# Token projections in three fp32r passes, warm-up in fp32r, first loads and bias windows reordered

## The chip, the cores and the metric

The kernel runs on one Trainium2 chip, on all 8 of its cores (two dies of four). Each core does 4 of the 32 batches with every weight; the cores do not talk to each other. The time is the device time of the slowest core, in microseconds (us). A core has TensorE (matmul; PE in the profile, PEld its weight loads), VectorE (DVE), ScalarE (ACT), GpSimd (POOL) and SyncE (SP), which here only issues transfers. Each engine works through its own list of instructions in order and waits on semaphores.

## What is computed

One audio tower of depth 1, all in float32: a token projection with a readout row, one attention block with a relative-position bias, and a gated feed-forward block whose weights are integers.

```python
# X: [32, 256, 256]; the first token of each batch is its "readout"
readout, other = X[:, :1, :], X[:, 1:, :]
h = gelu(other @ W1 + readout @ W2 + b)                 # [32, 255, 256], exact gelu
# attention: 16 heads of 64
q, k, v = split(layernorm(h) @ qkv_w.T)
scores = q @ k.T * 64 ** -0.5 + emb_weight[rel_buckets]  # a bias for each head and distance
h = h + softmax(scores) @ v @ o_w.T
# feed-forward, hidden 768, weights int32 scaled by 1/127
n = layernorm(h)
h = h + (silu(n @ wg.T) * (n @ wu.T)) @ wd.T
```

## The kernel before

Every engine's program is written out by hand. Most matmuls are in fp32r, a form of fp32 with fewer bits that TensorE takes in one pass. To keep precision, each operand is split in a high half (the value rounded to fp32r) and a low half (the value less the high half), and `split_mm` multiplies hi*hi, hi*lo and lo*hi into one sum. ScalarE makes the high halves and VectorE or GpSimd the low ones.

Weights are loaded whole by SP in ten loads, numbered in the order in which they are built: 0 wqk (queries, first 512 columns), 1 wqk (keys, first 512), 2 wv (first 512), 3 and 4 wqk (the other halves of queries and keys), 5 wv (the other half), 6 wo, 7 wg, 8 wu, 9 wd. Loads 0 to 5 have 512 KB each, 6 has 1024 KB, 7 to 9 have 768 KB each. They are split in 22 pieces: loads 0 to 5 give pieces 0 to 11 (two each), load 6 gives 12 to 15, loads 7 to 9 give 16 to 21. The integer ones (16 to 21) get their high half from GpSimd: `INT_HI_EARLY = (16, 17)` ahead of the steps, and `INT_HI_AT = {0: (18,), 1: (19,), ...}` at the end of the step of that number. On ScalarE pieces 6 to 9 stand ahead of `gelu(3)`, piece 10 is in step 0, and 11 and 12 are in step 1.

The front: TensorE warms up with 8 fp32 matmuls of 128 columns, computes the readout row (`readouts`, L472 and L473), and then `tokens(batch)` for four batches of two tiles of 128 rows. A tile is two fp32 matmuls (L482) of the loaded columns `xt` with `w1`, and one that adds the readout row (L486); an fp32 matmul leaves two records in the trace. Between them stands the one-hot matmul (L766), which builds the bias of each head by distance. VectorE negates it, ScalarE stores it to DRAM (`bias_rows`, 32 KB), and SP, which waits for that store (`rel_stored`), then loads eight windows of it, one for each pair of heads (384 KB each, `load_bias`), which fill the table `bias`.

The steps: `step(G)` for G = 0 to 35, eight pairs of heads for each of four batches, staggered. For pair G, TensorE computes the scores in step G (L534) and transposes the probabilities in step G + 1 (L551, `probs_transposed`; for pair 0 ahead of the scores of pair 1). VectorE adds the bias and takes the maximum (L1046), ScalarE takes the exponential (L834), VectorE the inverse of the sum (L1060), and GpSimd multiplies by it (L394, `normalise_probs`), in step G + 1 and so after the casts of step G. The matmuls with v (L563), the projection with wo, and the feed-forward of the batch before are woven into the same steps.

## Time and profile before

| | |
|---|---|
| median of 3 runs | 277.12 us (274.14 to 277.42) |
| profiled execution, span of the slowest core (core 6) | 271.4 us |
| spans of all cores | 264.1 to 271.4 us |
| profiled span against the median | 5.7 us less; a span runs from a core's first instruction to its last, and a time has also what lies around it |
| TensorE matmul busy | 251.4 us (93%) |
| VectorE, ScalarE, GpSimd busy | 76%, 66%, 56% |

The profiled execution is one execution, and only its span is known, not its device time. Busy shares are means over the whole span; the digits of the page's slices show how they change with time. The trace can be read for each core by itself.

### The profile page before, as it was taken

What the parts mean: (1) busy time and instruction counts of PE and PEld (TensorE: products, weight loads), DVE (VectorE), ACT (ScalarE), POOL (GpSimd) and SP (SyncE); (2) the same over time, 40 slices, a digit from 0 to 9 for tenths busy, and PEclk for the clock granted to TensorE, in tenths of its full rate; (3) what the DMA queues carried; (4) which work ended last, traced back from release to release, by engine and by line L of the source; (5) the groups of instructions that cost most, each with busy time, mean ns of one, the idle gap of its engine ahead of it and who ended that gap; (6) DMA issues with size and microseconds to landing.
All of it is one profiled execution on the core that took longest, in us unless ns stands there. A gap on an engine that the chain in (4) does not pass through costs nothing.

```text
span 271.4 us, 6160 instructions; the slowest of 8 cores (264.1 to 271.4 us)
## 1 busy us (share of the span) xinstructions
PE 251.4 (93%) x2258; PEld 221.9 (82%) x2258; DVE 207.6 (76%) x630; ACT 180.4 (66%) x497; POOL 152.8 (56%) x190
## 2 busy tenths in 40 slices
PE   8799998986789979999999999999999999888893
PEld 5445776976788879899999998999999999778793
DVE  0070467889978999988977999989778999877561
ACT  2132487777896887778876667788775778884060
POOL 3011212679677746996665469957546676573142
PEclk9655599999999999999999999999999999999999
DMA  5895999200000000000000000000001000000001
GB/s 132 230 308 166 247 249 271 82 0 0 2 0 4 1 4 2 0 2 1 2 0 2 17 26 4 0 2 0 2 0 42 1 4 2 0 4 0 20 21 43
DMA packets 8938, 12.85 MB, mean 47 GB/s; under 512 B 925, under 2 KB 6346, under 8 KB 8906
## 3 DMA queue, kind: packets, MB, share of 16 engines
q1 hardware_dynamic: 8504, 12.32, 16.4%
q8 instruction: 20, 0.33, 0.5%
q10 hardware_dynamic: 402, 0.11, 0.3%
q14 instruction: 12, 0.10, 0.1%
HBM read 11.34 MB, written 1.08 MB: 46 GB/s over the span
## 4 chain that ended last, share of the span: by engine, by line
PE 63%; DVE 15%; ACT 11%; issue 5%; DMA 2%; POOL 1%; SPq 0%; POOLq 0%; DVEq 0%; ACTq 0%
PE ps L464 35%; PE ps L563 7%; PE ps L534 7%; ACT prob L834 6%; PE ps L482 5%; PE ps L551 4%; DVE prob L1046 4%; PE ps L486 3%; DMA w<-tok_w 2%; DVE pT L1054 2%; DVE qk L1022 2%; PE ps L499 1%; ACT qk L820 1%; DVE heads L1082 1%; DVE heads L1084 1%
## 5 line engine op out<-in xcount | busy, mean ns | idle before, releaser
L394 POOL TENSOR_TENSOR prob<-prob,inv 128x510 f32<-128x510 f32 x63 | 64.3, 1039 | 48.1 <-DVE inv L1060 47.9
L834 ACT ACTIVATE prob<-prob,neg_top 128x255 f32<-128x255 f32 x128 | 63.5, 500 | 6.5 <-DVE neg_top L1046 6.4
L841 ACT ACTIVATE pT<-ps 128x512 fp32r<-128x512 f32 x64 | 34.8, 596 | 31.0 <-PE ps L551 31.0
L1046 DVE CUSTOM_DVE_ANT_0 prob<-ps,bias 128x255 f32<-128x255 f32 x128 | 47.3, 419 | 5.0 <-PE ps L534 4.1
L464 PE MATMUL ps<-xnT,wqk_hi 128*128 128x256 f32 x256 | 49.2, 291 | 0.6 <-DVE qk L1022 0.6
L563 PE MATMUL ps<-pT,v 128*128 128x256 f32 x256 | 39.1, 289 | 8.6 <-DVE pT L1054 8.4
L563 PEld LDWEIGHTS ps<-pT,v 128*128 128x128 f32 x256 | 33.8, 189 | 11.6 <-DVE pT L1054 10.2
L464 PEld LDWEIGHTS ps<-xnT,wqk_hi 128*128 128x128 f32 x256 | 40.2, 192 | 3.1 <-DVE qk L1022 1.0
L1054 DVE TENSOR_TENSOR pT<-ps,pT 128x512 fp32r<-128x512 f32 x64 | 41.6, 683 | 0.1
L464 PE MATMUL ps<-xnT,wqk_lo 128*128 128x256 f32 x128 | 36.3, 283 | 0.0
L534 PE MATMUL ps<-qk 64*128 64x256 f32 x384 | 31.4, 296 | 0.0
L464 PE MATMUL ps<-wo_hi,oT 128*128 128x256 f32 x128 | 28.1, 282 | 0.8 <-DVE oT L1074 0.8
L534 PEld LDWEIGHTS ps<-qk 64*128 64x128 f32 x384 | 24.7, 185 | 4.4 <-issue 0.3
L1022 DVE TENSOR_TENSOR qk<-ps,qk 128x512 fp32r<-128x512 f32 x32 | 21.8, 682 | 4.8 <-ACT qk L820 4.8
L464 PEld LDWEIGHTS ps<-xnT,wqk_lo 128*128 128x128 f32 x128 | 24.6, 192 | 0.0
L464 PE MATMUL ps<-wv_hi,xnT 128*128 128x512 f32 x64 | 23.6, 409 | 1.0 <-DVE wv_lo L980 0.7
L834 ACT ACTIVATION_READ_ACCUMULATOR prob<-prob,neg_top 128x1 f32 x128 | 24.4, 190 | 0.0
L402 POOL TENSOR_TENSOR oT<-heads,oT 128x256 fp32r<-128x256 f32 x31 | 22.9, 740 | 2.5
L464 PEld LDWEIGHTS ps<-wo_hi,oT 128*128 128x128 f32 x128 | 22.0, 189 | 1.1 <-DVE oT L1074 1.0
L846 ACT ACTIVATE moved<-ps 128x512 f32<-128x512 f32 x32 | 19.1, 597 | 5.0 <-PE ps L563 4.3
L551 PE MATMUL ps<-ident,prob 64*128 64x64 f32 x512 | 21.3, 222 | 0.4 <-POOL prob L394 0.4
L820 ACT ACTIVATE qk<-ps 128x512 fp32r<-128x512 f32 x32 | 18.8, 588 | 2.9 <-PE ps L464 2.9
(106 smaller groups left out, 473.4 us busy)
## 6 DMA issues: line engine op xcount, KB each, us to landing
bias<-bias_rows SPq DMA_DIRECT2D x8, 384.0 KB, 12.2
wqk_raw<-w_qk SPq DMA_DIRECT2D x4, 512.0 KB, 11.1
xt<-x_cols SPq DMA_DIRECT2D x4, 256.0 KB, 9.4
wv_raw<-w_v SPq DMA_DIRECT2D x2, 512.0 KB, 12.4
wo_raw<-w_o SPq DMA_DIRECT2D x1, 1024.0 KB, 12.0
wg_raw<-w_gate SPq DMA_DIRECT2D x1, 768.0 KB, 14.2
wu_raw<-w_up SPq DMA_DIRECT2D x1, 768.0 KB, 8.0
wd_raw<-w_down SPq DMA_DIRECT2D x1, 768.0 KB, 15.1
```

The costliest lines, as they stand in the source:

```text
L394: pool.tensor_tensor(pr, pr, by, ALU.mult).then_inc(prob_done, 1)
L402: pool.tensor_tensor(oT[:, g % 2, 1, :], heads[:], oT[:, g % 2, 0, :].bitcast(F32), ALU.subtract).then_inc(o_lo, 1)
L464: mm = pe.matmul(dst, lhs(a, k), rhs(b, k), start=(start and n == 0), stop=(stop and n == last), skip_group_check=skip)
L534: mm = pe.matmul(ps[:, bank_s[hh], t * T:(t + 1) * T], qk[r, g % 2, a, t * P:(t + 1) * P], qk[r, g % 2, b, T:2 * T], start=(n == 0), stop= ...
L551: mm = pe.transpose(ps[:, bank_t[half], c:c + DH], prob[r, g % 2, hh, t, k * P:(k + 1) * P], ident[r, r])
L563: mm = pe.matmul(ps[:, bank_a, hh * T:(hh + 1) * T], v[:, k, g, hh * P:(hh + 1) * P], pT[:, hh, b, k, :], start=(b == 0 and k == 0 and hh ...
L820: act.activation(qk[:, g % 2, 0], ps[:, bank_qk, :], ACT.Copy).then_inc(qk_hi, 1)
L834: ex = act.activation(pr, pr, ACT.Exp, bias=neg_top[:, g % 2, hh, t:t + 1], scale=-1.0, accum_out=total[:, g % 2, hh, t:t + 1])
L841: act.activation(transposed(0, half), transposed_in(half), ACT.Copy).then_inc(pT_hi, 1)
L1022: dve.tensor_tensor(qk[:, g % 2, 1], ps[:, bank_qk, :], qk[:, g % 2, 0].bitcast(F32), ALU.subtract).then_inc(qk_lo, 1)
L1046: ins = dve.tensor_tensor_reduce(prob[:, g % 2, hh, t, 0:S], ps[:, bank_s[hh], t * T:t * T + S], falling(2 * g + hh, WINDOW - 1 - b0), 1.0 ...
L1054: dve.tensor_tensor(transposed(1, half), transposed_in(half), transposed(0, half).bitcast(F32), ALU.subtract).then_inc(pT_lo, 1)
```

## The change

It has four parts. (1) Token tiles are computed by `split_mm` from high and low halves of `xt` and `w1`, with new buffers `x_hi`, `x_lo`, `w1_hi`, `w1_lo`; ScalarE makes `w1_hi`, VectorE `w1_lo`, GpSimd `x_hi` of all batches and `x_lo` of batches 1 to 3, VectorE `x_lo` of batch 0. (2) The readout row is kept as a high half in rows 0 to 3 and a low half in rows 32 to 35 of `r_rows`, and added by one fp32r matmul with `pick`. (3) The warm-up is 44 fp32r matmuls of 256 columns, and further warm matmuls (`keep_warm`) stand between the token tiles. The one-hot matmul comes ahead of the readouts. (4) SP's list of loads has another order, ScalarE's small loads too, and several pieces of weights move on ScalarE and VectorE.

```diff
-        WARM_UP = 8
+        WARM_UP = 44
...
+                sp.dma_start(w1[:], tok_w[0:D, :].rearrange("(k p) n -> p k n", p=P)).then_inc(w1_in, 16)
+                load_x(0)
                 sp.dma_start(w2[:], tok_w[D:2 * D, :].rearrange("(k p) n -> p k n", p=P)).then_inc(r_in, 16)
-                load_x(0)
-                sp.dma_start(w1[:], tok_w[0:D, :].rearrange("(k p) n -> p k n", p=P)).then_inc(w1_in, 16)
+                load_x(1)
                 load_weights(0)
-                load_x(1)
                 load_weights(1)
+                load_x(2)
                 load_x(3)
-                load_x(2)
-                load_weights(4)
                 load_weights(2)
-                load_weights(3)
-                load_weights(5)
-                load_weights(7)
                 sp.wait_ge(rel_stored, 16)
                 load_bias(0)
+                load_weights(3)
+                load_weights(4)
+                load_bias(1)
+                load_weights(6)
+                load_bias(2)
+                load_weights(5)
+                load_bias(3)
+                load_weights(7)
+                load_bias(4)
                 load_weights(8)
-                load_weights(6)
-                load_bias(1)
+                load_bias(5)
                 load_weights(9)
-                load_bias(2)
-                for g in range(3, PAIRS):
-                    load_bias(g)
+                load_bias(6)
+                load_bias(7)
...
+                def x_high(batch):
+                    pool.wait_ge(x_in[batch], 16)
+                    if batch >= X_BUFFERS:
+                        pool.wait_ge(tok_mm, count(TT, batch - X_BUFFERS, TT - 1))
+                    for t in range(TT):
+                        pool.tensor_copy(x_hi[:, batch % X_BUFFERS, t, :], xt[:, batch, t, :]
+                                         ).then_inc(x_split_hi[batch], 1)
...
+                x_high(0)
+                x_high(1)
+                x_low(1)
                 layer_rstd(0, 0)
+                for batch in range(2, B):
+                    x_high(batch)
+                    x_low(batch)
                 for n in INT_HI_EARLY:
                     integer_high(n)
...
-                def tokens(batch, tiles=range(TT)):
-                    pe.wait_ge(x_in[batch], 16)
-                    for t in tiles:
+                def tokens(batch):
+                    if batch == 0:
+                        pe.wait_ge(w1_split_lo, 1)
+                    at = batch % X_BUFFERS
+                    for t in range(TT):
                         dst = ps[:, tok_bank(batch, t), t * D:(t + 1) * D]
-                        for k in range(KD):
-                            pe.matmul(dst, xt[:, batch, t, k * P:(k + 1) * P], w1[:, k, :],
-                                      start=(k == 0), stop=False)
+                        pe.wait_ge(x_split_lo[batch], t + 1)
+                        split_mm(dst, lambda a, k: (x_hi, x_lo)[a][:, at, t, k * P:(k + 1) * P],
+                                 lambda b, k: (w1_hi, w1_lo)[b][:, k, :], range(KD), stop=False)
                         if batch == 0 and t == 0:
-                            pe.wait_ge(r_out, 1)
-                        pe.matmul(dst, ident[0:B, batch:batch + 1].broadcast_to([B, P]), r_sb[:],
+                            pe.wait_ge(r_lo, 1)
+                            pe.wait_ge(picked, 2)
+                        pe.matmul(dst, pick[:, batch:batch + 1].broadcast_to([P, P]), r_rows[:],
                                   start=False, stop=True).then_inc(tok_mm, 1)
...
+                def keep_warm(n, width=D):
+                    for _ in range(n):
+                        pe.matmul(ps[:, bank_qk, 0:width], warm[:, 0:P], warm[:, 0:width],
+                                  start=True, stop=True)
...
                 pe.wait_ge(warm_set, 1)
-                for _ in range(WARM_UP):
-                    pe.matmul(ps[:, bank_qk, 0:P], warm[:], warm[:], start=True, stop=True)
-                pe.wait_ge(r_in, 48)
-                pe.wait_ge(consts, 5)
-                readouts()
-                pe.wait_ge(w1_in, 16)
-                tokens(0)
+                keep_warm(WARM_UP)
                 pe.wait_ge(hot_in, 32)
                 pe.matmul(ps[0:H, bank_s[0], 0:REL], emb_sb[:], hot_sb[:], start=True, stop=True
                           ).then_inc(rel_mm, 1)
+                pe.wait_ge(r_in, 48)
+                pe.wait_ge(consts, 9)
+                readouts()
+                keep_warm(6)
+                tokens(0)
+                keep_warm(8, P)
                 tokens(1)
-                tokens(2, [0])
+                keep_warm(8)
+                keep_warm(8, DH)
                 norm_transposed(0, 0)
-                tokens(2, [1])
+                keep_warm(4)
+                tokens(2)
                 queries_keys(0, 0)
                 tokens(3)
...
+                act.dma_start(emb_sb[:], emb).then_inc(hot_in, 16)
+                act.dma_start(hot_sb[:], one_hot).then_inc(hot_in, 16)
                 act.dma_start(rt[:], readout.rearrange("(k p) n -> p k n", p=P)).then_inc(r_in, 16)
                 act.dma_start(b_row[:], tok_b.rearrange("(a n) -> a n", a=1)).then_inc(r_in, 16)
-                act.dma_start(hot_sb[:], one_hot).then_inc(hot_in, 16)
-                act.dma_start(emb_sb[:], emb).then_inc(hot_in, 16)
                 act.wait_ge(consts, 3)
                 act.activation(table[:, 0:1], table[:, 1:2], ACT.Gelu).then_inc(table_set, 1)
+                w1_high()
+                act.wait_ge(rel_out, 1)
+                act.dma_start(rel_dram[:, 0:REL], rel_sb).then_inc(rel_stored, 16)
+                readouts_high()
+                gelu(0)
                 piece_high(0)
                 piece_high(1)
-                gelu(0)
                 piece_high(2)
-                act.wait_ge(rel_out, 1)
-                act.dma_start(rel_dram[:, 0:REL], rel_sb).then_inc(rel_stored, 16)
                 piece_high(3)
                 gelu(1)
-                piece_high(4)
                 norm_hi(0, 0)
                 gelu(2)
+                queries_keys_hi(0, 0)
+                piece_high(4)
                 piece_high(5)
-                queries_keys_hi(0, 0)
                 for n in HI_BEFORE_GELU:
                     piece_high(n)
                 gelu(3)
...
+                dve.tensor_copy(pick[0:B, :], ident[0:B, 0:B]).then_inc(picked, 1)
...
+                dve.wait_ge(w1_split_hi, 1)
+                dve.tensor_tensor(w1_lo[:], w1[:], w1_hi[:].bitcast(F32), ALU.subtract
+                                  ).then_inc(w1_split_lo, 1)
+                x_low(0, 0)
+                dve.wait_ge(r_hi, 1)
+                dve.tensor_tensor(r_rows[R_LO:R_LO + B, :], ps[0:B, bank_t[0], 0:D],
+                                  r_rows[0:B, :].bitcast(F32), ALU.subtract).then_inc(r_lo, 1)
+                x_low(0, 1)
                 layer_sums(0, 0, gelu_done)
                 layer_var(0, 0)
+                piece_low(0)
+                normalise(0, 0)
```

## Rows read from the trace of the kernel before

**Rows 1.** The page, 40 equal slices of 6.8 us, in tenths

```profile
PEclk9655599999999999999999999999999999999999
DMA  5895999200000000000000000000001000000001
```

**Rows 2.** Timeline, TensorE, core 6: start, duration, engine, line, [idle before]

```profile
8.45 1.60 PE L482 MATMUL ps<-w,xt 128*128 128x256 f32 x4 [1.77 <-DMA w<-tok_w]
...
19.24 2.08 PE L482 MATMUL ps<-w,xt 128*128 128x256 f32 x4
...
22.40 2.08 PE L482 MATMUL ps<-w,xt 128*128 128x256 f32 x4
...
29.45 0.80 PE L464 MATMUL ps<-xnT,wqk_hi 128*128 128x256 f32 x2
...
32.18 1.37 PE L482 MATMUL ps<-w,xt 128*128 128x256 f32 x4
...
35.78 0.98 PE L534 MATMUL ps<-qk 64*128 64x256 f32 x12
```

**Rows 3.** Windows of 1 us, core 6: PE busy, clock, DMA, GB/s

```profile
9.00:10.00 1.00, 1.00 (x4) 0.50 0.90 182
...
32.00:33.00 1.00, 1.00 (x5) 0.57 0.92 249
```

**Rows 4.** Timeline, GpSimd, core 6

```profile
26.29 1.60 POOL L414 CAST wg_hi<-wg_raw 128x768 fp32r<-128x768 int32 x2 [7.00 <-DMA wg_raw<-w_gate]
32.92 0.83 POOL L414 CAST wu_hi<-wu_raw 128x768 fp32r<-128x768 int32 x1 [5.04 <-DMA wu_raw<-w_up]
39.33 1.04 POOL L394 TENSOR_TENSOR prob<-prob,inv 128x510 f32<-128x510 f32 x1 [5.58 <-DVE inv L1060]
40.79 1.04 POOL L394 TENSOR_TENSOR prob<-prob,inv 128x510 f32<-128x510 f32 x1 [0.42 <-DVE inv L1060]
```

**Rows 5.** Cores' spans and clock, and GpSimd's timeline of core 0

```profile
core 0: 264.1 us, clock 0.981
...
core 6: 271.4 us, clock 0.956
...
31.07 1.04 POOL L394 TENSOR_TENSOR prob<-prob,inv 128x510 f32<-128x510 f32 x1 [2.32 <-DVE inv L1060]
```

**Rows 6.** SP's queue: issues, issue of load 4 to its landing, bias windows

```profile
8.48 0.74 SPq L314 DMA_DIRECT2D wqk_raw<-w_qk  x1
...
24.41 0.37 SPq L320 DMA_DIRECT2D bias<-bias_rows  x1
...
wqk_raw<-w_qk SPq DMA_DIRECT2D x1, 512.0 KB, 9.1
...
L320 SPq DMA_DIRECT2D bias<-bias_rows x8: 371/1210/4603, 24.4 to 38.1; - x8
...
bias<-bias_rows SPq DMA_DIRECT2D x8, 384.0 KB, 12.2
```

**Rows 7.** ScalarE's queue: the store of the bias rows, and its landing

```profile
16.91 0.32 ACTq L948 DMA_DIRECT2D bias_rows<-moved  x1
...
bias_rows<-moved ACTq DMA_DIRECT2D x1, 31.9 KB, 7.5
```

**Rows 8.** Timeline, TensorE, core 6, steps 1 and 2

```profile
43.90 0.95 PE L534 MATMUL ps<-qk 64*128 64x256 f32 x12
...
45.55 0.48 PE L464 MATMUL ps<-wv_hi,xnT 128*128 128x512 f32 x1 [0.69 <-DVE wv_lo L980]
...
51.69 0.66 PE L551 MATMUL ps<-ident,prob 64*128 64x64 f32 x16
```

**Rows 9.** Timeline, ScalarE, core 6: weight pieces, gelu of batch 3, first exponential

```profile
32.91 2.18 ACT L790 ACTIVATE wqk_hi<-wqk_raw 128x512 fp32r<-128x512 f32 x4
...
35.89 0.66 ACT L806 ACTIVATE xt<-ps 128x256 f32<-128x256 f32 x2 [0.81 <-PE ps L486]
...
37.98 0.49 ACT L834 ACTIVATE prob<-prob,neg_top 128x255 f32<-128x255 f32 x1
```

More of the change, by code:

```diff
@@ L47 @@
 WINDOW = T + P
+X_BUFFERS = 2
+R_LO = 32
 PARTS = ((0, 0), (0, 1), (1, 0))
@@ L131, in tower_kernel @@
             hot_sb = sb("hot_sb", [BUCKETS, REL], F32, early)
-            r_sb = sb("r_sb", [B, D], F32, early)
             b_row = sb("b_row", [1, D], F32, early)
@@ L136, in tower_kernel @@
             ones_row = sb("ones_row", [1, P], F32, early)
-            warm = sb("warm", [P, P], F32, early)
+            warm = sb("warm", [P, D], F32R, early)
+            w1_hi = sb("w1_hi", [P, KD, D], F32R, early)
+            w1_lo = sb("w1_lo", [P, KD, D], F32R, early)
+            r_rows = sb("r_rows", [P, D], F32R, early)
+            pick = sb("pick", [P, B], F32R, early)
             ones_col = sb("ones_col", [P, 1], F32, early)
@@ L141, in tower_kernel @@
             lo_sum = sb("lo_sum", [1, 1], F32, early)
+            with ExitStack() as until_tokens:
+                x_hi = sb("x_hi", [P, X_BUFFERS, TT, KD * P], F32R, until_tokens)
+                x_lo = sb("x_lo", [P, X_BUFFERS, TT, KD * P], F32R, until_tokens)
             squares = sb("squares", [P, F], F32, early)
@@ L221, in tower_kernel @@
         r_mm = sem("r_mm")
-        r_out = sem("r_out")
+        r_hi, r_lo = sem("r_hi"), sem("r_lo")
+        picked = sem("picked")
+        w1_split_hi, w1_split_lo = sem("w1_split_hi"), sem("w1_split_lo")
+        x_split_hi = [sem(f"x_split_hi{batch}") for batch in range(B)]
+        x_split_lo = [sem(f"x_split_lo{batch}") for batch in range(B)]
         bias_in = [sem(f"bias_in{g}") for g in range(PAIRS)]
@@ L366, in _, with x_low @@
                 pool.memset(prob[:], 0.0).then_inc(consts, 1)
-                pool.wait_ge(consts, 7)
+                pool.memset(r_rows[:].bitcast(F32), 0.0).then_inc(consts, 1)
+                pool.memset(pick[:].bitcast(F32), 0.0).then_inc(consts, 1)
+                pool.wait_ge(consts, 9)
+                def x_high(batch):
[5 more added lines that the diff above has]
+                                         ).then_inc(x_split_hi[batch], 1)
+                def x_low(batch):
+                    for t in range(TT):
+                        pool.wait_ge(x_split_hi[batch], t + 1)
+                        pool.tensor_tensor(x_lo[:, batch % X_BUFFERS, t, :], xt[:, batch, t, :],
+                                           x_hi[:, batch % X_BUFFERS, t, :].bitcast(F32), ALU.subtract
+                                           ).then_inc(x_split_lo[batch], 1)
                 def piece_low(n):
@@ L983, in piece_low, with x_low @@
                                                  ALU.subtract).then_inc(piece_lo, 1)
+                def x_low(batch, t):
+                    dve.wait_ge(x_split_hi[batch], t + 1)
+                    dve.tensor_tensor(x_lo[:, batch, t, :], xt[:, batch, t, :],
+                                      x_hi[:, batch, t, :].bitcast(F32), ALU.subtract
+                                      ).then_inc(x_split_lo[batch], 1)
                 def layer_sums(n, batch, ready):
@@ L1204, in any_low_half @@
                     dve.tensor_scalar(ffn_has_lo[:], lo_sum[:], 0.0, None, ALU.is_gt).then_inc(lo_reduced, 1)
-                dve.memset(warm[:], 1.0).then_inc(warm_set, 1)
-                dve.wait_ge(r_mm, 1)
-                dve.tensor_copy(r_sb[:], ps[0:B, bank_t[0], 0:D]).then_inc(r_out, 1)
-                piece_low(0)
-                piece_low(1)
+                dve.memset(warm[:].bitcast(F32), 1.0).then_inc(warm_set, 1)
+                dve.wait_ge(consts, 9)
+                dve.tensor_copy(pick[0:B, :], ident[0:B, 0:B]).then_inc(picked, 1)
+                dve.tensor_copy(pick[R_LO:R_LO + B, :], ident[R_LO:R_LO + B, R_LO:R_LO + B]
+                                ).then_inc(picked, 1)
                 dve.wait_ge(rel_mm, 1)
```

14 lines of the change are left out of this document (11 added, 3 removed).

## The prediction

> **What bounds the kernel now.** I read the slices of the page first [rows 1]: TensorE is shown at half clock for some 24 us near the start and at full clock after, and the DMA engines are busy until about 50 us and then idle. So the front, up to 50 us, is a stage of its own. The timeline of TensorE there [rows 2] shows it busy from 8.45 to 35.78 us. One token tile (four records of L482 and the readout row of L486) takes 22.40 - 19.24 = 3.16 us; there are eight, 25 us. After 32 us the last two take 35.78 - 32.18 = 3.60 us, 1.8 each. The windows [rows 3] put the fall to 0.50 (1.2 GHz) at about 9 us, after TensorE had been idle for 1.77 us [rows 2], and the return to 1.00 (2.4 GHz) in the window of 32 us, 3.1 us after the fp32r matmuls of L464 began at 29.45 us.
>
> Then I asked which instruction joins the front to the rest. It is GpSimd's first normalisation of probabilities (L394), at 39.33 us [rows 4]. From there to the end is 271.4 - 39.33 = 232.1 us on core 6 and 264.1 - 31.07 = 233.0 us on core 0 [rows 5]. Core 0, whose mean granted clock is the higher one, came there 8.3 us sooner and ended 7.3 us sooner. So a microsecond won or lost at that instruction is one at the end, unless the step behind it changes. What comes before it in program order on GpSimd is the point of this prediction: the casts of load 7 (wg, before the steps) and of half of load 8 (wu, in step 0). In the trace they start when their loads land, 26.3 and 32.9 us [rows 4]. They are 6.4 us early, so they cost nothing now.
>
> **Token projections.** A tile goes from two fp32 matmuls and an fp32 row to six fp32r matmuls and an fp32r row. Twelve fp32r matmuls of the same width took 32.18 - 29.45 = 2.73 us at half clock [rows 2], 0.23 each, so a tile takes 7 x 0.23 = 1.6 us there and about 0.8 us at full clock, against 3.16 and 1.8. The eight tiles fall from 25 to 28 us (as they ran) to 6.5, or 13 at half clock.
>
> **Warm-up.** 44 matmuls instead of 8: 44 x 0.23 = 10 us at half clock, 5 at full, and about 7.5 if the clock rises on the way. They cover the wait for w1, which landed at 8.4 us as third in the queue and now is first. Then come the one-hot matmul, the readouts, 34 further warm matmuls in five groups, the wide ones 0.12 us each at full clock, and the tokens between them. If the clock stays up, tokens(0) end near 12.5 us, the normalisation follows, and the scores of step 0 can start at about 22 us, instead of 35.78. The trace of before has no such stretch, so its bounds are 19 and 28 us. The value hardly matters, for the reason below.
>
> **Splits.** w1_high, w1_lo, x_high, x_low and the two halves of the readout row are 20 new instructions on ScalarE, VectorE and GpSimd, each 0.4 to 0.7 us by the rows of their like (0.62 a half piece, four in 2.18 us [rows 9]; GpSimd's are bounded by 1.04 [rows 4]). They stand on the path to tokens(0) with about 3 us and beside other work after it; on GpSimd they all come before load 7 lands. Cost at the end: nothing, as long as the next part holds.
>
> **Order of loads.** This decides. Before, SP's queue had loads 0 to 5 and 7 ahead of its wait for the bias table's store, and load 8 second after it. Now it has w1, x0, w2, x1, loads 0, 1, x2, x3, load 2, and then waits; behind the wait come bias 0, load 3, load 4, bias 1, load 6, bias 2, load 5, bias 3, load 7, bias 4, load 8. So everything GpSimd and ScalarE need for step 0, loads 3, 4, 5, 7 and 8, is queued behind a wait and behind five bias windows.
>
> When does the wait end? The store was issued at 16.91 us and landed 7.5 us later [rows 7], which is SP's next issue, 24.41 us [rows 6]. Now the one-hot matmul runs right after the warm-up, the store is issued at about 10 us, and lands at about 17 (15 if the queue it shares the engines with is shorter by then, 20 if the warm-up runs at half clock throughout). The 3072 KB queued before it were also the first 3072 KB before; they landed with load 4 at 8.48 + 9.1 = 17.6 us [rows 6]. That leaves the queue just empty, as it was at 24 to 26 us.
>
> How long to load 8? After the wait of before, bias 0 and load 8 (1152 KB) landed 32.9 - 24.4 = 8.5 us after it. The remaining 4480 KB, to the last bias window, landed at 38.1 + 12.2 = 50.3 us [rows 6], in 17.4 us: 257 KB/us. Now load 8 is the end of 384 x 5 + 512 x 3 + 1024 + 768 x 2 = 6016 KB behind the wait. It lands 8.5 + (6016 - 1152) / 257 = 27.4 us after it: at 44.4 us. Bounds: if the queue never runs empty, 17.6 + 6016 / 257 = 41.0; if the store lands at 20, 47.4.
>
> So the first L394 starts at 44.4 + 0.83 (the cast) = 45.2 us, instead of 39.33: a loss of 5.9. TensorE waits for it with its transposes of probabilities. Their second half needs both L394, 45.2 + 2.0 = 47.2 us, and they end at about 47.6. From their end (the scores' start) to the next transposes took 51.69 - 43.90 = 7.8 us [rows 8], of which 0.69 was a wait for a low half of wv that is now long ready: 7.1. That gives 54.7 instead of 51.69, so 2.9 of the 5.9 us come back, because the matmuls of that step were already in hand.
>
> But TensorE has then been nearly idle from about 25 to 46 us. It fell to half clock after 1.77 us of idleness before, and came back 3.1 us after the fp32r matmuls began; half of 3.1 is 1.6 us lost (bounds: nothing, and the whole 7.1 us again if it stays down through them). The page TensorE: Matmul & The Clock Gate of the Trainium skill (part 1, on what is actually happening) has the throttled clock as the default state, which activity releases; by that rule the warm-up's clock is bought in the wrong place, since the long idle stretch comes after it. By that rule the trace agrees: the fall at 9 us follows the idle stretch before 8.45 us [rows 2, 3].
>
> **Sum**, against the profiled execution's span: 271.4 + 5.9 - 2.9 + 1.6, rounded down for pieces of load 5 and 6 that ScalarE and VectorE now do while they wait (0.3): 275.7 us, +4.3. The median of the runs is 277.12, 5.7 more than the span; the span is the slowest core's, and I carry the difference over: 281.4 us.
>
> The page DMA: Bandwidth & Descriptors of the Trainium skill (section on issuing engines not being separate DMA queues) says that transfers of all issuing engines interleave on the same 16 engines. The 7.5 us of a 32 KB store [rows 7] agree; were the store free of the load queue, the wait would end before the queue is empty and cost nothing, which is the 41.0 above and 278 us.
>
> **Rivals.** (A) The queue doesn't gate, and the front gets its full gain. Then ScalarE sets the first L394: load 4 lands at about 17 + 8.5 + 1.0 = 26.5, then four pieces 2.18 us, gelu and table 37.98 - 35.89 = 2.1, and 1.35 from the exponential to L394 [rows 9, 4]: 32.1, that is 7.2 us sooner than before, 269.9 us. For it: the clock and TensorE's 13 us. Against: it needs 6016 KB between 17 and 31 us, 430 KB/us, and 257 is what was seen. (B) Slower by over 2%: the store lands late. If the emb table or the warm-up at half clock (10 us) puts the one-hot matmul at 11 to 13 us, the store is issued at 13 to 14 and lands at 20 to 21, load 8 at 48, and the end is 3.6 us later again: 285. It decides from a landing of load 8 past 45.6 us, since 2% is 5.5 us. (C) The loads run faster, as the GB/s of the first 20 us suggest, or TensorE keeps its clock: load 8 at 39 to 41 us, 276 to 278. (D) The projections aren't faster, since three passes and their splits take what four took: the sum stays as it is, as load 8 sets it; 281.
>
> **Numbers.** Forecast 0.42, D, which gives the same time, 0.03, C 0.17, B 0.28, A 0.06, and 0.04 for a small gain that none of them names. A measurement of this kernel can tell about 2% from no change, so: faster by over 2% (under 271.6) 0.07; within 2% 0.57; slower (over 282.7) 0.36, from B and the upper part of the forecast's own spread. The range reaches over C and most of B: 275 to 285.5.
>
> **What would show it.** Right: GpSimd's casts of the integer weights wait for wg and wu to about 40 and 44 us and the first L394 follows at once; TensorE is idle for over 10 us between 25 and 45 with the clock back at 0.50; scores of step 0 start before 25 us; the tiles take 0.8 us at full clock; the last step's interval is as before. Wrong: the first L394 waits for VectorE's inverse rather than for a load; load 8 lands before 40 us; or the span from the first L394 is not near 232 us.

## The result, and the profile after

The changed kernel took 282.29 us (median of 4 runs, 281.43 to 283.56), against 277.09 us for the kernel before (4 runs). The ratio is 1.030, with a 95% interval of 1.0205 to 1.040: slower. It stands above the quotient of the two medians, 1.019, because it compares only executions in the chip's faster state. In the three groups of runs below, the kernel before has medians of 274.3 to 275.8 us. The profiled execution took 281.43 us; its slowest core, core 5, has a span of 279.6 us, and the eight spans lie between 275.8 and 279.6.

The page of the changed kernel, slices of 7.0 us, answers to [rows 1]:

```profile
PEclk9999955599869999999999999999999999999999
...
DMA  5969999200000000000000010000000100000011
```

The half-clock stretch is nearly as long as before, some 20 us, but it has moved from the token tiles to the time from about 34 to 54 us. The DMA engines are busy to the same 50 us.

The timeline of TensorE on core 5 (start, duration, engine, line, operation; in brackets the idle time before it and what ended it) answers to [rows 2, 8]:

```profile
1.18 8.07 PE L538 MATMUL ps<-warm 128*128 128x256 f32 x44 [1.18 <-DVE warm L1272]
...
9.18 1.03 PE L807 MATMUL ps<-hot_sb,emb_sb 32*16 32x511 f32 x2
...
12.42 0.32 PE L502 MATMUL ps<-w_hi,x_hi 128*128 128x256 f32 x1
...
13.28 0.30 PE L502 MATMUL ps<-w_hi,x_hi 128*128 128x256 f32 x1
...
24.68 0.96 PE L581 MATMUL ps<-qk 64*128 64x256 f32 x12
...
33.56 0.50 PE L502 MATMUL ps<-xnT,wqk_hi 128*128 128x256 f32 x2 [3.38 <-DVE qk L1088]
...
48.54 0.69 PE L598 MATMUL ps<-ident,prob 64*128 64x64 f32 x8 [12.60 <-POOL prob L426]
...
49.44 0.69 PE L598 MATMUL ps<-ident,prob 64*128 64x64 f32 x8 [0.21 <-POOL prob L426]
...
49.89 1.63 PE L581 MATMUL ps<-qk 64*128 64x256 f32 x12
...
59.09 0.65 PE L598 MATMUL ps<-ident,prob 64*128 64x64 f32 x16
```

The reader is to see three things. The warm-up ends at 9.2 us, and a token tile takes 13.28 - 12.42 = 0.86 us instead of 1.8 to 3.16. The scores of step 0 start at 24.68 us, 11.1 us sooner than on core 6 of before. Then TensorE waits 12.60 us for the first normalised probabilities, until 48.54 us.

GpSimd's timeline on core 5 answers to [rows 4]:

```profile
42.33 1.59 POOL L446 CAST wg_hi<-wg_raw 128x768 fp32r<-128x768 int32 x2 [19.73 <-DMA wg_raw<-w_gate]
...
46.57 0.83 POOL L446 CAST wu_hi<-wu_raw 128x768 fp32r<-128x768 int32 x1 [2.65 <-DMA wu_raw<-w_up]
...
47.36 2.03 POOL L426 TENSOR_TENSOR prob<-prob,inv 128x510 f32<-128x510 f32 x2
```

The first L426 (L394 of before) starts 0.8 us after load 8 (wu) landed and follows the cast of it at once. It does not wait for VectorE's inverse, as it did before. It starts at 47.36 us instead of 39.33.

TensorE's granted clock on core 5, by windows (length, PE busy with its count of records, clock, DMA share, GB/s), answers to [rows 3]:

```profile
12.00:18.00 6.00, 6.00 (x54) 1.00 0.49 152
...
24.00:30.00 6.00, 5.93 (x43) 1.00 0.97 230
...
36.00:42.00 6.00, 0.00 (x0) 0.50 0.97 282
...
42.00:48.00 6.00, 0.00 (x0) 0.50 1.00 275
...
52.00:54.00 2.00, 2.00 (x6) 0.50 0.01 4
...
54.00:58.00 4.00, 4.00 (x26) 0.91 0.00 0
```

The clock is full through the token tiles, 0.50 while TensorE is idle, and 0.50 still for the first 6 us of work after that (48.54 to about 54.7 us; a mean of 0.91 in the 4 us from 54 means half clock for 0.7 us of them).

The chain that ended last (start, duration, what) has changed its nature between 10.95 and 47.4 us:

```profile
10.95 4.79 DMA bias_rows<-moved
...
15.75 0.38 SPq L332
...
30.22 16.30 DMA wu_raw<-w_up
...
46.57 0.83 POOL wu_hi L446
...
47.40 2.00 POOL prob L426 x2
```

It runs over the store of the bias rows, SP's own list of issues, and the transfer of load 8. Before, the same stretch ran over TensorE, ScalarE and VectorE.

### The profile page after: what moved, and what is told of

It is laid out like the page before. It is cut to its first block, busy times and chain, and to the rows that moved or that the text cites. A ratio compares the mean times of both kernels' runs of the same rounds, so it can differ in the third digit from the quotient of the medians.

```text
span 279.6 us, 6327 instructions; the slowest of 8 cores (275.8 to 279.6 us)
## 1 busy us (share of the span) xinstructions
PE 247.6 (89%) x2328; PEld 228.8 (82%) x2328; DVE 211.1 (75%) x635; ACT 181.1 (65%) x499; POOL 162.2 (58%) x206
## 4 chain that ended last, share of the span: by engine, by line
PE 51%; DVE 19%; ACT 8%; DMA 8%; issue 6%; SPq 5%; POOL 2%; POOLq 0%; DVEq 0%
PE ps L502 30%; PE ps L581 7%; PE ps L610 7%; DMA wu_raw<-w_up 6%; DVE prob L1112 5%; ACT prob L883 4%; PE ps L598 4%; DVE pT L1120 3%; PE ps L538 3%; SPq L326 3%; SPq L332 2%; DMA bias_rows<-moved 2%; DVE heads L1148 1%; DVE qk L1088 1%; DVE stats L1057 1%
## 5 line engine op out<-in xcount | busy, mean ns | idle before, releaser
L426 POOL TENSOR_TENSOR prob<-prob,inv 128x510 f32<-128x510 f32 x63 | 64.2, 1037 | 41.4 <-DVE inv L1126 41.1
L890 ACT ACTIVATE pT<-ps 128x512 fp32r<-128x512 f32 x64 | 34.8, 596 | 42.9 <-PE ps L598 42.9
L598 PE MATMUL ps<-ident,prob 64*128 64x64 f32 x512 | 22.4, 228 | 13.3 <-POOL prob L426 13.3
L581 PE MATMUL ps<-qk 64*128 64x256 f32 x384 | 32.7, 305 | 0.0
L598 PEld LDWEIGHTS ps<-ident,prob 64*128 64x128 f32 x512 | 20.7, 143 | 14.0 <-issue 12.9
L581 PEld LDWEIGHTS ps<-qk 64*128 64x128 f32 x384 | 25.9, 194 | 4.3 <-issue 0.2
L502 PE MATMUL ps<-wo_hi,oT 128*128 128x256 f32 x128 | 28.7, 286 | 0.8 <-DVE oT L1140 0.8
L502 PE MATMUL ps<-wv_hi,xnT 128*128 128x512 f32 x64 | 24.6, 425 | 0.4 <-DVE neg_top L1112 0.2
## 6 DMA issues: line engine op xcount, KB each, us to landing
wo_raw<-w_o SPq DMA_DIRECT2D x1, 1024.0 KB, 15.7
wd_raw<-w_down SPq DMA_DIRECT2D x1, 768.0 KB, 17.3
```

What stands on the lines that cost most here:

```text
L426: pool.tensor_tensor(pr, pr, by, ALU.mult).then_inc(prob_done, 1)
L502: mm = pe.matmul(dst, lhs(a, k), rhs(b, k), start=(start and n == 0), stop=(stop and n == last), skip_group_check=skip)
L581: mm = pe.matmul(ps[:, bank_s[hh], t * T:(t + 1) * T], qk[r, g % 2, a, t * P:(t + 1) * P], qk[r, g % 2, b, T:2 * T], start=(n == 0), stop= ...
L598: mm = pe.transpose(ps[:, bank_t[half], c:c + DH], prob[r, g % 2, hh, t, k * P:(k + 1) * P], ident[r, r])
L890: act.activation(transposed(0, half), transposed_in(half), ACT.Copy).then_inc(pT_hi, 1)
```

## The experiments

Twelve kernels ran, in three groups of four; those of a group shared a chip and the runs of the kernel before. "First L394" stands for GpSimd's first normalisation of probabilities whatever its line is, and "second transposes" for TensorE's transposes of the probabilities of pair 1. The ratios come from several executions of each kernel; the other columns, in us, are those of the profiled execution's eight cores (e8 is read by its time alone).

| kernel | ratio to before, 95% | load 8's cast starts | first L394 | slowest span |
|---|---|---|---|---|
| before | 1 | 27.5 to 32.9 | 31.1 to 39.3 | 271.4 |
| changed | 1.030 [1.021, 1.040] | 43.7 to 47.6 | 44.5 to 48.3 | 279.6 |
| e1 casts later | 0.989 [0.980, 0.998] | not ahead of it | 29.4 to 30.6 | 267.6 |
| e2 loads as before | 0.970 [0.965, 0.975] | 28.2 to 31.4 | 30.4 to 32.2 | 265.4 |
| e3 before, new loads | 1.037 [1.031, 1.044] | 44.1 to 52.1 | 44.9 to 52.9 | 285.3 |
| e4 two loads ahead of the wait | 1.013 [1.005, 1.020] | 40.4 to 44.1 | 41.1 to 44.9 | 275.6 |
| e5 110 warm in the idle stretch | 1.016 [1.011, 1.021] | 42.7 to 45.2 | 43.5 to 46.0 | 277.7 |
| e5b 70 warm in it | 1.023 [1.016, 1.030] | 42.4 to 47.5 | 43.2 to 48.3 | 278.6 |
| e6 loads and casts | 0.974 [0.965, 0.983] | not ahead of it | 29.4 to 32.8 | 266.8 |
| e7 loads, less warm-up | 0.982 [0.975, 0.990] | 28.5 to 31.7 | 30.7 to 33.2 | 266.8 |
| e8 before, casts later | 0.997 [0.991, 1.003] | not ahead of it | - | - |
| e9 loads, more warm-up | 0.971 [0.964, 0.978] | 28.1 to 31.9 | 30.4 to 32.6 | 265.5 |
| e10 before, warm-up alone | 0.972 [0.955, 0.988] | 30.1 to 32.9 | 31.6 to 33.7 | 266.1 |
| e11 all together | 0.970 [0.960, 0.979] | not ahead of it | 30.1 to 33.9 | 267.1 |

**The order of loads, undone and alone.** The changed kernel with SP's list behind x3 as it was:

```diff
-                load_weights(2)
-                sp.wait_ge(rel_stored, 16)
-                load_bias(0)
-                load_weights(3)
-                load_weights(4)
-                load_bias(1)
-                load_weights(6)
...
+                load_weights(4)
+                load_weights(2)
+                load_weights(3)
+                load_weights(5)
+                load_weights(7)
+                sp.wait_ge(rel_stored, 16)
+                load_bias(0)
+                load_weights(8)
+                load_weights(6)
+                load_bias(1)
+                load_weights(9)
+                load_bias(2)
...
```

> The changed kernel with SP's list behind x3 as it was: loads 4, 2, 3, 5, 7, then the wait, bias 0, loads 8, 6, bias 1, load 9, bias 2 to 7. Only the order of loads goes back, the fp32r projections and the warm-up stay. Queue theory: load 8 lands at about 31 us, the first L426 starts at 32 to 33 us and the span is 232.2 us more, 264.5 to 266, a ratio of 0.96 to 0.975 to the kernel before. Rival, the splits and added matmuls cost the time: ratio stays above 1.02. Rival, the clock in the idle stretch: it would fall by no more than 2 us.

It was 3.0% faster than the kernel before, where the changed kernel was 3.0% slower. No other engine's list differs. GpSimd's timeline of core 3:

```profile
26.45 2.62 POOL L446 CAST wg_hi<-wg_raw 128x768 fp32r<-128x768 int32 x2 [3.56 <-DMA wg_raw<-w_gate]
...
31.06 0.83 POOL L446 CAST wu_hi<-wu_raw 128x768 fp32r<-128x768 int32 x1 [1.99 <-DMA wu_raw<-w_up]
...
31.85 1.04 POOL L426 TENSOR_TENSOR prob<-prob,inv 128x510 f32<-128x510 f32 x1
```

Load 8 lands at 31 us and no longer at 46.5, and the first L394 comes 15 us sooner. The span is 265.4 - 31.85 = 233.6 us more, a little above the 232.2 I expected. On cores 3, 4 and 6 the first L394 still follows the cast of load 8 at once; on the other five it waits for VectorE's inverse, as before, so there load 8 no longer sets it.

The converse, the kernel before with nothing but the new list (its wait, loads and bias windows in the order of the change):

> The kernel before with nothing but SP's list in the new order: fp32 projections, 8 warm-up matmuls. Queue theory: the store of the bias rows is still issued at about 17 us and lands at 22 to 24, load 8 lands some 27 to 30 us after that, at 50 to 53 us, and the span is 51 to 54 plus 232.2, 283 to 286 us: slower than the changed kernel, ratio to the kernel before 1.035 to 1.06. Rival, the splits and added matmuls cost the time: ratio 1.00, as this kernel has none of them. Rival, only the clock: 1.00 to 1.01.

Measured 1.037, slowest span 285.3 us. GpSimd's timeline of core 6:

```profile
48.90 1.59 POOL L417 CAST wg_hi<-wg_raw 128x768 fp32r<-128x768 int32 x2 [26.34 <-DMA wg_raw<-w_gate]
...
52.13 0.83 POOL L417 CAST wu_hi<-wu_raw 128x768 fp32r<-128x768 int32 x1 [1.64 <-DMA wu_raw<-w_up]
...
52.92 2.03 POOL L397 TENSOR_TENSOR prob<-prob,inv 128x510 f32<-128x510 f32 x2
```

The store did not behave as expected. It was issued at 20.18 us and not at 17, and it took 1.6 us and not 5 to 7. By then SP's queue had been empty for over 3 us, as the window (TensorE busy, clock, DMA share, GB/s) shows:

```profile
bias_rows<-moved ACTq DMA_DIRECT2D x1, 31.9 KB, 1.6
...
17.00:20.00 3.00, 3.00 (x6) 1.00 0.00 0
```

The two misses nearly cancel, and the wait ends at 21.76 us, in the range expected. From there to load 8's landing it is 30.3 us, as in the changed kernel (30.8).

So the order alone costs as much as the whole change lost, and more, without one fp32r projection in it; and the splits and added matmuls, which the second rival blamed, are in e2 and do no harm there. The time from the first L394 to the end is 285.3 - 52.92 = 232.4 us here, and 232.2 in the changed kernel. Nearly all of the loss is the lateness of one instruction.

**The casts, moved out of the way.** The changed kernel, loads in the new order:

```diff
-        INT_HI_EARLY = (16, 17)
-        INT_HI_AT = {0: (18,), 1: (19,), 5: (20,), 7: (21,)}
+        INT_HI_EARLY = ()
+        INT_HI_AT = {2: (16, 17), 3: (18,), 4: (19,), 5: (20,), 7: (21,)}
```

> The changed kernel with GpSimd's casts of the integer weights moved behind the first probabilities (pieces 16 and 17 at the end of step 2, 18 in step 3, 19 in step 4); the loads stay in the new order. Queue theory (the loss is that GpSimd's first L426 waits behind the casts for load 8, 46.6 us on core 5): the first L426 starts at 32 to 33 us, next ScalarE's piece 10 and the second values matmul wait for load 5 (38.2 us), the second transposes of probabilities come at about 47 to 49 us instead of 59.1, and the span falls by 10 to 12 us, to 267.5 to 269.5, a ratio to the kernel before of 0.975 to 0.985. Rival, the splits and added matmuls cost the time: nothing changes, ratio 1.03. Rival, the clock that falls in the idle stretch costs it: the span falls by no more than 2 us.

The profiled spans came out as expected (slowest 267.6 us), the ratio did not: 0.989 against 0.975 to 0.985. The profiled execution was the quickest of four, and the slowest cores of others took 268.9 and 271.5 us. ScalarE's and TensorE's timelines of core 0 show the next gate:

```profile
36.81 0.63 ACT L839 ACTIVATE wv_hi<-wv_raw 128x512 fp32r<-128x512 f32 x1 [4.05 <-DMA wv_raw<-w_v]
```

```profile
35.93 1.12 PE L598 MATMUL ps<-ident,prob 64*128 64x64 f32 x16
...
39.51 0.77 PE L502 MATMUL ps<-wv_hi,xnT 128*128 128x512 f32 x1 [1.08 <-DVE wv_lo L1040]
...
47.03 0.66 PE L598 MATMUL ps<-ident,prob 64*128 64x64 f32 x16
```

The first L394 comes at 30.63 us on this core, but now ScalarE waits for load 5 until 36.81 us, and TensorE's values matmul of step 1 behind it until 39.51. From the first L394 to the second transposes it takes 47.03 - 30.63 = 16.4 us, against 12.4 before; this is the worst core, the others have 13.4 to 14.9. The casts were the first thing in line behind the late loads, not the only one. It is the same queue that is late, and load 5 now shows it.

**The wait inside the queue.** Loads 3 and 4 ahead of the wait:

```diff
                 load_weights(2)
+                load_weights(3)
+                load_weights(4)
                 sp.wait_ge(rel_stored, 16)
                 load_bias(0)
-                load_weights(3)
-                load_weights(4)
                 load_bias(1)
```

> The changed kernel with loads 3 and 4 moved ahead of SP's wait for the bias store, right behind load 2; what follows keeps its order, and load 8 is still the same number of bytes from the start of the queue. It asks how much of load 8's lateness is the queue running empty at the wait. Queue theory: the wait ends at 16 us as before, while 1024 KB are still on their way, so that the 2 to 3 us of empty queue go and load 8 lands 2 to 3.5 us sooner (41 to 44 us on the slow cores), and the span falls by as much, ratio to the kernel before 1.005 to 1.02. Rival, the wait costs nothing and only the bytes ahead of load 8 count: ratio stays at about 1.025 to 1.03.

Load 8's cast starts at 41.9 us in the mean of the eight cores, against 45.3 in the changed kernel, with the same bytes ahead of it. So 3.4 us of its lateness is the queue that runs empty at the wait. The other 12.2 us against e2 (29.7 in the mean) go with 2560 KB more ahead of it, 210 KB/us; this is less than the 257 KB/us of before, so not all of it is explained by bytes. The ratio fell from 1.030 to 1.013.

**The clock in the idle stretch.** Warm matmuls ahead of the first transposes of probabilities, 110 in one kernel and 70 in another:

```diff
                     if G == 1:
                         transpose_banks_free()
+                        for _ in range(70):
+                            pe.matmul(ps[:, bank_o, 0:D], warm[:, 0:P], warm[:, 0:D], start=True, stop=True)
                         probs_transposed(0, 0)
```

> The changed kernel with 110 more warm matmuls of 256 columns (about 12.5 us at full clock) on TensorE in step 1, ahead of the first transposes of probabilities, in its idle stretch of 35.7 to 48.5 us. Queue theory with a clock term of 1.6 us: load 8 lands as before, the granted clock is 1.00 at the first transposes, the time from the first L426 to the second transposes falls from 11.7 to about 10 us and the span by 1.5 to 2 us. Rival, the clock is the whole loss: the span falls by 5 us or more. Rival, the clock term is nothing: no change of the span from the first L426 to the end, 232.2 us.

> As the run with 110 warm matmuls in the idle stretch, with 70 of them, so that they end at about 46 us and not at 50.75, after the probabilities were ready. Theory with a clock term: from the first L426 to the second transposes of probabilities 9.3 to 9.8 us instead of 11.7, and a span from the first L426 to the end of 230 us instead of 232.2; ratio to the kernel before 1.005 to 1.02. Rival, no clock term: 11.7 and 232.2 as in the changed kernel.

With 110, they took up to 14.75 us instead of 12.5, since they start at half clock, and ended after the probabilities were ready (on core 2 at 50.8 us against 47.5). The clock was up, but on most cores of this execution the overrun took much of what it gave: from the first L394 to the second transposes 10.7 to 13.5 us. The ratio, 1.016, is still below the changed kernel's 1.030. The slowest span fell by 1.9 us, as expected, but in this execution the latest first L394 also came 2.3 us sooner (46.0 against 48.3), and the runs do not part these two. With 70, the cores part in two, and this tells it. On core 1 load 8 came early, and TensorE was idle for 0.75 us; on core 5 it came late, and TensorE was idle for 4.44 us again. Timeline and windows of core 1:

```profile
34.38 9.12 PE L781 MATMUL ps<-warm 128*128 128x256 f32 x70
...
44.25 0.46 PE L598 MATMUL ps<-ident,prob 64*128 64x64 f32 x8 [0.75 <-POOL prob L426]
...
52.57 0.65 PE L598 MATMUL ps<-ident,prob 64*128 64x64 f32 x16
```

```profile
46.00:48.00 2.00, 2.00 (x16) 1.00 0.64 228
```

and of core 5:

```profile
35.89 9.05 PE L781 MATMUL ps<-warm 128*128 128x256 f32 x70
...
49.38 0.69 PE L598 MATMUL ps<-ident,prob 64*128 64x64 f32 x8 [4.44 <-POOL prob L426]
...
59.31 0.66 PE L598 MATMUL ps<-ident,prob 64*128 64x64 f32 x16
```

```profile
46.00:48.00 2.00, 0.00 (x0) 0.82 1.05 247
...
50.00:52.00 2.00, 1.70 (x20) 0.50 0.23 86
```

From the first L394 it is 52.57 - 43.16 = 9.4 us to the second transposes on core 1, and 59.31 - 48.29 = 11.0 us on core 5. Cores 1 and 6, whose clock held, have 9.4; the other six have 11.0 to 11.6; the changed kernel has 10.8 to 12.2. So keeping the clock is worth 1.6 to 2.2 us within this kernel. That the run came out at 1.023 and not near 1.01 is a miss of my expectation: the slowest cores are those whose loads land last, and these had lost their clock again.

**What the fp32r projections are worth.** Three kernels ask for it. First, e2 with 8 warm matmuls of 256 columns at the start and none between the tokens:

```diff
-        WARM_UP = 44
+        WARM_UP = 8
...
-                keep_warm(6)
                 tokens(0)
-                keep_warm(8, P)
                 tokens(1)
-                keep_warm(8)
-                keep_warm(8, DH)
                 norm_transposed(0, 0)
-                keep_warm(4)
                 tokens(2)
```

> The changed kernel with the loads behind x3 as before, and with 8 warm matmuls at the start instead of 44 and none between the tokens. It parts the gain of the fp32r projections from that of the added warm matmuls. If the fp32r projections alone hold the clock up: the granted clock returns within 5 us of the first token tile, scores of step 0 start at 24 to 27 us and the ratio is within 0.01 of the 0.970 with all warm matmuls. Rival, the warm matmuls are what holds it: the tiles run at half clock (1.6 us each), the normalisation and first queries and keys too, scores start at 28 us or later and the ratio is 0.98 to 0.99.

The ratio is 0.982, as the rival wanted, and its interval touches that of e2 only at 0.975; but scores of step 0 start at 24.1 to 26.5 us, where the rival wanted 28 or later. So the warm matmuls bring about 1% beside the fp32r tiles, and its cause is not shown: the medians of the eight spans are the same in the two profiled executions (264.8 us), and only the slowest core differs (266.8 against 265.4).

Then the converse, the kernel before with warm matmuls alone. Its projections stay in fp32 and its loads in their order:

```diff
-            warm = sb("warm", [P, P], F32, early)
+            warm = sb("warm", [P, D], F32R, early)
...
-                for _ in range(WARM_UP):
-                    pe.matmul(ps[:, bank_qk, 0:P], warm[:], warm[:], start=True, stop=True)
+                keep_warm(34)
                 pe.wait_ge(r_in, 48)
                 pe.wait_ge(consts, 5)
                 readouts()
+                keep_warm(10)
                 pe.wait_ge(w1_in, 16)
                 tokens(0)
+                keep_warm(8)
...
                 tokens(1)
+                keep_warm(8)
                 tokens(2, [0])
```

> The kernel before, fp32 projections and its own loads, with fp32r warm matmuls alone: 34 of 256 columns at the start, 10 ahead of the first token tile, 8 after batch 0 and 8 after batch 1. It asks whether the gain of 3% seen with the old loads is that of fewer passes or that of the clock. If the clock is all: granted clock 1.00 through the token tiles on most cores, scores of step 0 at 27 to 29 us, slowest span 264 to 268, ratio 0.97 to 0.98. Rival, it is the passes: the clock falls in the fp32 tiles all the same and the ratio is 0.99 to 1.00.

The ratio is 0.972, that of e2 within the intervals, though its own is wide (0.955 to 0.988). TensorE's timeline of core 0, and two rows of the cores' mean clock:

```profile
1.18 6.57 PE L497 MATMUL ps<-warm 128*128 128x256 f32 x34 [1.18 <-DVE warm L1213]
...
10.45 1.03 PE L482 MATMUL ps<-w,xt 128*128 128x256 f32 x4
...
12.03 1.13 PE L482 MATMUL ps<-w,xt 128*128 128x256 f32 x4
...
28.68 0.98 PE L539 MATMUL ps<-qk 64*128 64x256 f32 x12
```

```profile
core 0: 265.7 us, clock 0.987
...
core 4: 263.7 us, clock 1.000
```

The fp32 tiles run at full clock: the first two start 12.03 - 10.45 = 1.58 us apart. The scores of step 0 start at 28.68 us, 7.1 us sooner than in [rows 2]. In e2 they start another 4 us sooner, at 23.7 to 24.9 against 28.0 to 28.8, and that brings nothing, because the first L394 comes at 31.6 to 33.7 us here and at 30.4 to 32.2 there. On five cores of this kernel and on three of e2 it starts 0.8 us after the cast of load 8 does, that is as soon as this cast is done. There the landing of load 8 takes the gain away; on the others ScalarE's and VectorE's work for step 0 stands in between.

**Cures on top of each other.** Both cures together:

> The changed kernel with both cures: loads behind x3 as before and GpSimd's casts later. Queue theory: once load 8 lands at 29 to 31 us, just ahead of the exponentials, the casts no longer hold anything, so that moving them too brings at most 0.5 us: ratio 0.965 to 0.975, as with the loads alone (0.970). Rival, the casts cost by their own length: another 1 to 2 us faster.

0.974, no gain over e2's 0.970. Later casts have their own cost once they hold nothing: on core 0 the second and the third transposes are 52.18 - 45.66 = 6.5 us apart, against 5.85 in e2.

The casts moved in the kernel before:

> The kernel before with GpSimd's casts of the integer weights later, and nothing else. The prediction said that these casts were 6 us early there and cost nothing. Then the ratio is 1.00 within its interval, or up to 1 us slower where the casts now stand beside the low halves of wo. Rival, they already cost something in the kernel before: 0.99 or less.

0.997, as the prediction's "they cost nothing now" wants, within an interval of 0.991 to 1.003.

More warm-up in TensorE's idle stretch of e2 (30 matmuls at the head of step 1):

```diff
+                    if G == 1:
+                        for _ in range(30):
+                            pe.matmul(ps[:, bank_o, 0:D], warm[:, 0:P], warm[:, 0:D], start=True, stop=True)
                     if pair(G + 1) and G > 0:
```

> The changed kernel with the loads behind x3 as before, and 30 more warm matmuls ahead of the queries and keys of pair 2, in TensorE's 3.7 us of idleness in which its clock fell to half. Theory: the clock stays at 1.00 from 30 to 45 us, the queries and keys of pair 2 take 1.4 instead of 2.7 us, the step behind them is at full clock too, and the span falls by 1.5 to 3 us to 262.5 to 264, ratio 0.96 to 0.965, faster than both kernels. Rival, GpSimd and VectorE set these steps and TensorE's clock doesn't matter: 0.970 as without them.

0.971, and not 0.960 to 0.965. The median of the eight spans fell by 1 us (264.75 to 263.75), but the slowest stayed at 265.5, and the slowest is the metric. With the casts later and the halves of pair 1's queries and keys ahead of the exponentials of pair 0 as well:

```diff
+                        queries_keys_hi(0, 1)
                         exps(0, 0, 0)
                         values_hi(0, 0)
                         exps(0, 0, 1)
...
                         add_bias(0, 0, 1)
+                        queries_keys_lo(0, 1)
                         inverse(0, 0, 0)
```

> Loads as before, casts later, 30 warm matmuls ahead of the queries and keys of pair 2, and the high and low halves of pair 1's queries and keys ahead of the exponentials of pair 0. Theory: TensorE's idle stretch before pair 2 (3.7 us) goes almost entirely, the first transposes come 2.5 instead of 4.0 us after the first L426, and the span falls by 1 to 1.5 us against the 263.1 to 265.5 without: ratio 0.96 to 0.967. Rival, the exponentials come later by the 1.2 us that now stands before them, and nothing is won: 0.97.

0.970, the rival's value: seven cores at 263.8 to 265.6 us, one at 267.1. The first transposes come 4.4 us after the first L426 on core 0 (30.39 and 34.8), not 2.5. These versions, e2, e9, e10 and e11, are all about 3% faster than the kernel before (e10's interval reaches 0.988), which makes them 5 to 6% faster than the changed one, and the runs can't tell them apart.

## Why the prediction was right or wrong

The mechanism was right: the late load 8 holds the first L394, and with it the end. The time was near, 281.4 predicted and 282.29 measured, but partly by luck. The span was missed by 3.9 us in one direction and the step from span to time by 3.9 us in the other. The forecast's class was not right: the largest chance (0.57) stood on a change within 2%, and the ratio is 1.030.

- **The joint** (a microsecond at the first L394 is one at the end): right within 2 us. 232.2 us from there to the end on core 5 of the changed kernel, 230.1 to 232.4 on its eight cores, and 232.4 on core 6 of e3. But the sum had 275.7 - 45.2 = 230.5 us there, for the 1.6 us that were to come back, and on core 5 none of it is left at the end. Of the 1.7 us, 0.9 are missing by the second transposes (below). The other 0.8 go behind them: from the second transposes to the end it is 279.6 - 59.09 = 220.5 us, against 271.4 - 51.69 = 219.7 before. There the clock falls again, on cores 2 to 5, which have 220.2 to 220.7 us in this stretch; the other four keep it and have 219.4 to 219.6. Windows of core 5, and of core 1:

```profile
75.00:82.00 7.00, 6.38 (x45) 0.51 0.01 2
```

```profile
75.00:82.00 7.00, 5.37 (x58) 1.00 0.01 2
```

- **Token tiles and warm-up**: 0.86 us a tile (0.8 predicted); a warm-up of 8.07 us (7.5); scores of step 0 at 24.7 us (23.9 to 27.8 on the eight cores), where 22 was taken between bounds of 19 and 28. The first tile starts at 12.42 us, when tokens(0) were to be nearly done. Right that it doesn't matter at the end.
- **The end of SP's wait**: predicted 17, measured 15.75. The store took 4.8 us and not 7 (4.7 to 6.2 on the eight cores, against 5.6 to 8.0 before), and was issued at 10.95 us (10 predicted). That fewer loads beside it make it quicker is borne out by e3, where it took 1.6 us beside none.
- **Load 8's landing**: the term that was mis-sized. 27.4 us after the wait were predicted, 30.8 measured (15.75 to 46.5), so that the first L394 lost 8.0 us on the slowest core and not 5.9. The page of the changed kernel places the loss; it has load 6's time from issue to landing:

```profile
wo_raw<-w_o SPq DMA_DIRECT2D x1, 1024.0 KB, 15.7
```

Load 6 was issued at 18.6 us and so landed at 34.3. From there the 3200 KB to the end of load 8 took 12.2 us, 262 KB/us, which is the 257 of the sum. But the first 2816 KB behind the wait took 34.3 - 15.75 = 18.5 us, where the sum's prices give 8.5 + (2816 - 1152) / 257 = 15.0. The sum was also wrong in taking the queue of before as empty when its wait ended at 24.41 us: load 7 was still on its way and landed at about 26.3 [rows 4]. The bound at 47.4 us held the landing, as did 41.0 for the core with the earliest (43.7). The part of the empty queue, 3.4 us by my bounds, is what e4 measured: 3.4.
- **What comes back behind it, and the clock**: 2.9 - 1.6 + 0.3 = 1.6 us were to come back; from the first L394 to the second transposes the time fell from 12.4 to 11.7, so 0.7 us did, and 0.2 to 1.6 on the eight cores. TensorE was idle from 36 us and not "nearly idle from about 25", and the half clock lasted 6.2 us of the work behind it and not 3.1. The clock term of 1.6 us is at the lower end of e5b's 1.6 to 2.2. Without it the interval is 9.4 us (e5b, cores 1 and 6), so that 12.4 - 9.4 = 3.0 us come back where 2.9 + 0.3 were predicted; on core 5 the clock took 11.7 - 9.4 = 2.3 of them.
- **Span to time**: wrong. I carried 5.7 us from span to time. Every execution for which both are known has 1.7 to 1.9 us (281.43 - 279.6; e2 267.2 - 265.4; a run of the kernel before 273.12 - 271.3). The profiled execution of before thus took about 273.2 us (an estimate, 271.4 + 1.8) and was a quick one. The front of this kernel varies with the clock: most of its cores that kept it end at 260 to 264 us, and others of the same executions at 267 to 274. So the span was missed by 3.9 us (275.7 against 279.6), and the carry gave 3.9 back. Against a typical execution of before, whose slowest core ends at about 275.3 us, the change costs 5.2 us rather than 8.2.
- **Rivals.** (A), the front's full gain, didn't come with this order of loads; e2 shows it with the old order, and its first L394 at 30.4 to 32.2 us is where (A) put it (32.1). (B) had the right outcome, load 8 past 45.6 us and over 2% slower, by another cause: the store was not late (issued at 9.9 to 11.1 us on the eight cores), the bytes behind the wait were slow. (C), faster loads, neither. (D) didn't happen: a tile takes 0.86 us, against 1.6 to 1.7 in fp32 at full clock (e10). But fewer passes bring no more at the end than a kept clock does (e2 and e10), which no rival had.
- **The clock.** The clock is at 0.50 while TensorE is idle (36 to 48 us) and rises after work has begun, in the window from 54 us. So far this agrees with the rule of the page TensorE: Matmul & The Clock Gate of the Trainium skill (part 1, on what is actually happening), that activity releases the throttle. The fp32 tiles of before don't fit it: TensorE is busy without a gap on core 6 and stays at 0.50. For fp32 tiles the measurement decides. Windows of that core (TensorE busy, clock, DMA share, GB/s):

```profile
10.00:20.00 10.00, 10.00 (x19) 0.50 0.99 309
20.00:30.00 10.00, 10.00 (x24) 0.50 0.74 171
```

What stays open: why the first 2816 KB behind the wait took some 3.5 us more than the prices of before give. They took 15.7 to 18.5 us on the cores of the changed kernel, and 15.8 to 17.9 us on six cores of e3 (11.2 and 11.6 on the other two), so it doesn't need the rest of the change. The bias windows lie between the weights now and mostly behind them before, and no run parts the windows from the weights.

## What to carry to other kernels

Before a list of transfers is reordered, write down which instruction of each engine waits for each of them, and above all what stands behind those waits in program order; a cast for a much later stage can hold back the stage at hand. Putting a wait into the middle of a transfer queue puts every later load behind it, and a queue that runs empty there costs more, 3.4 us here. And where a stretch runs at half clock, first try matmuls that do nothing but keep TensorE busy: here fp32r ones at the start and between the tiles gave as much (0.972) as rewriting the projections (0.970).

## What the runs showed of the hardware

- fp32 matmuls and the clock: on core 6 of before, fp32 tiles at half clock went on at it for over 20 us with TensorE busy throughout. In e10 the same tiles, started at full clock with fp32r matmuls between batches, stayed at it on all eight cores (mean clock 0.987 to 1.000). Whether the matmuls between are needed is not shown: on core 0 of before the tiles of the first three batches started at full clock and kept it without them (1.00 from 9 to 22 us). The fp32r stretch of the changed kernel kept 1.00 on seven cores; core 6 was idle for 1.57 us before the readouts and then ran at 0.50 from 13.9 to 17.3 us.
- The page of the profile shows 1.00 for the first microseconds, but the 44 warm matmuls took 8.07 us, 0.18 each in the mean, while the seven matmuls of a tile, of the same width, took 0.86 us, 0.12 each. Their starts lie 0.21 us apart until 6.9 us and 0.12 us apart after: the first part of the warm-up ran at half clock, although the granted clock reads 1.00 there.
- A 32 KB store issued by ScalarE took 7.5 us beside a full load queue [rows 7] (5.6 to 8.0 on the eight cores), 4.7 to 6.2 us in the changed kernel, whose queue is shorter, 4.8 to 7.9 in e2, whose queue is long again, and 1.6 us in e3, where no load was on its way.
- The four cores of the changed kernel whose clock fell a second time, at 72 to 75 us, took about 1 us more than the other four (220.2 to 220.7 us from the second transposes to the end, against 219.4 to 219.6).
